# Indirect gathers issued in pairs that land before the next pair, all experts in one stage, and a combination shared by TensorE and VectorE

## The edit

Six things are done. (1) The 1024 gathers of the attention and the 98 of the last states go out two at a time, on two semaphores, and GpSimd waits until both have landed before it issues the next two. (2) All 49 pairs of experts run in the attention's stage, so the copy of the expert code inside the combination is gone; seven blocks instead of six are treated between pairs. (3) The combination has 14 slots instead of 10, four of them in memory that outlives the stages, and these four are loaded during the attention, behind the first block. (4) The gates are made in five parts (22, 22, 22, 22 and 10 tiles) instead of three. (5) About a quarter of the pairs of a part (half in the last) are still added up by VectorE; the others by TensorE, with diagonal matrices of the gates made by ScalarE, which also copies the sums out of PSUM. (6) Buffers of earlier stages are laid into memory that the later ones use, and the clearing of the states' tile moves ahead of the gathers of the attention. The diff, cut to its core (of the combination's SyncE block only what stands after the change):

```diff
-EARLY_PAIRS = 43
 TERMS = [0, 88, TILES]
 SPREAD_BEFORE = 22
 BLOCK = 128
 BLOCKS = GCOLS // BLOCK
 SPREAD_PAIR = 7
-BLOCK_PAIR = [11, 15, 21, 27, 33, 37]
+BLOCK_PAIR = [11, 15, 21, 27, 33, 39, 45]
+SLOTS = 14
+AHEAD = 4
+TOGETHER = 2
...
+        m.plan = keep("edge_plan", [P, 3 * ECOLS])
+        m.ns = m.plan[:, 0:TILES * STATE].rearrange("p (t c) -> p t c", c=STATE)
+        m.ys_ahead = keep("ys_ahead", [P, AHEAD, 2, EXPERTS, FEAT])
+        m.xs_ahead = m.plan[:, TILES * STATE:TILES * STATE + AHEAD * 2 * FEAT].rearrange(
+            "p (k t f) -> p k t f", t=2, f=FEAT)
...
-def late_experts(nc, sem, ctx, m, name, first, pairs):
...
+def load_pair(eng, m, i, k, y, x):
+
+    eng.dma_start(y, m.y_dram.rearrange("(t p) e f -> p t e f", p=P)[:, 2 * i:2 * i + 2, :, :]
+                  ).then_inc(m.s_load[k], 16)
+    eng.dma_start(x, m.x1_dram.rearrange("(t p) f -> p t f", p=P)[:, 2 * i:2 * i + 2, :]).then_inc(m.s_load[k], 16)
...
-        s_got = [sem(f"d_gathered{k}") for k in range(NBUF)]
+        s_got = [sem(f"d_gathered{k}") for k in range(TOGETHER)]
...
-            while i < EARLY_PAIRS:
+            while i < PAIRS:
...
@@ -1291,11 +1143,17 @@
                 sp.wait_ge(s_fin, b + 1)
                 sp.dma_start(state_rows[:, b * BLOCK:(b + 1) * BLOCK, :], got[:, b % NBUF, :, :]
                              ).then_inc(s_kept[b % NBUF], 16)
+                if b == 0:
+                    for e in range(EXPERTS):
+                        sp.wait_ge(s_st[e], 16 * AHEAD)
+                    for k in range(AHEAD):
+                        load_pair(sp, m, k, k, m.ys_ahead[:, k], m.xs_ahead[:, k])
...
                 spread(pool, m, t)
+            pool.memset(m.ns, 0.0).then_inc(s_clear, 1)
...
                 for j in range(BLOCK):
+                    n = b * BLOCK + j
+                    if n > 0 and n % TOGETHER == 0:
+                        for q in range(TOGETHER):
+                            pool.wait_ge(s_got[q], 16 * (n // TOGETHER))
                     pool.indirect_dma_start(got[:, k, j, 0:ROWF], None, m.row_dram,
                                             bass.IndirectOffsetOnAxis(
                                                 ap=m.src_sorted[:, b * BLOCK + j:b * BLOCK + j + 1], axis=0)
-                                            ).then_inc(s_got[k], 16)
-
+                                            ).then_inc(s_got[n % TOGETHER], 16)
+
+            pool.wait_ge(s_clear, 1)
...
-                v.wait_ge(s_got[b % NBUF], 16 * BLOCK * (b // NBUF + 1))
+                for q in range(TOGETHER):
+                    v.wait_ge(s_got[q], 16 * (BLOCK // TOGETHER) * (b + 1))
...
-        SLOTS = 10
-        ROUNDS = PAIRS // SLOTS
-        REST = PAIRS - ROUNDS * SLOTS
-
-        PART = [0, 2 * SLOTS, 4 * SLOTS, T]
+        PART = [0, 22, 44, 66, 88, T]
         PARTS = len(PART) - 1
-        ns = sb("ns", [P, T, STATE])
+        BY_VECTOR = [i for n in range(PARTS) for i in range(PART[n] // 2, PART[n + 1] // 2)
+                     if (i - PART[n] // 2) % (4 if n < PARTS - 1 else 2) == 0]
+        BY_TENSOR = [i for i in range(PAIRS) if i not in BY_VECTOR]
+        SUMS, DIAGS = 4, 3
+        ns = m.ns
...
+        ys_more = sb("ys", [P, SLOTS - AHEAD, 2, EXPERTS, FEAT])
+        xs_more = sb("xs", [P, SLOTS - AHEAD, 2, FEAT])
+        diag = sb("gate_diagonals", [P, DIAGS, 2, EXPERTS, P])
+        psum = [ctx.enter_context(nc.psum_tensor(f"f_sum{n}", [P, 2, FEAT], F32)) for n in range(SUMS)]
...
         @block.sync
         def _(sp):
+            for k in range(AHEAD, SLOTS // 2):
+                load_pair(sp, m, k, k, y_of(k), x_of(k))
             for n, a in enumerate((b_gat, gamma, beta)):
                 sp.dma_start(vec[:, n, :], a.rearrange("(o c) -> o c", o=1).to_broadcast([P, HE])).then_inc(s_c, 16)
+            for k in range(SLOTS // 2, SLOTS):
+                load_pair(sp, m, k, k, y_of(k), x_of(k))
+
+            def store(i):
+                k = i % SLOTS
+                if i in BY_VECTOR:
+                    sp.wait_ge(s_done_v, BY_VECTOR.index(i) + 1)
                 else:
+                    sp.wait_ge(s_done_t, BY_TENSOR.index(i) + 1)
+                if i == PAIRS - 1:
+                    sp.dma_start(out_t[:, T - 2, :], x_of(i)[:, 0, :]).then_inc(s_out[k], 16)
+                    sp.dma_start(out[FULL_TILES * P:NODES, :], x_of(i)[0:LAST_ROWS, 1, :]).then_inc(s_out[k], 16)
+                else:
+                    sp.dma_start(out_t[:, 2 * i:2 * i + 2, :], x_of(i)).then_inc(s_out[k], 16)
+
+            def refill(i):
+                k = i % SLOTS
+                sp.wait_ge(s_out[k], out0[k] + 16 * (i // SLOTS))
+                load_pair(sp, m, i, k, y_of(i), x_of(i))
+
+            for i in range(PAIRS):
+                store(i)
+                if 0 <= i - 2 < PAIRS - SLOTS:
+                    refill(i - 2 + SLOTS)
             for k in range(SLOTS):
+                sp.wait_ge(s_out[k], out0[k] + 16 * (len(range(k, PAIRS, SLOTS)) + (k == (PAIRS - 1) % SLOTS)))
...
-            pool.memset(ns[:], 0.0).then_inc(s_clear, 1)
-            pool.wait_ge(s_clear, 1)
             for part in range(PARTS):
                 for t in range(PART[part], PART[part + 1]):
+                    if t > 0 and t % TOGETHER == 0:
+                        for q in range(TOGETHER):
+                            pool.wait_ge(s_got[q], 16 * (t // TOGETHER))
                     pool.indirect_dma_start(ns[:, t, :], None, m.state_dram,
                                             bass.IndirectOffsetOnAxis(ap=m.last_pos[:, t:t + 1], axis=0),
-                                            bounds_check=GEDGES - 1, oob_is_err=False).then_inc(s_got[part], 16)
+                                            bounds_check=GEDGES - 1, oob_is_err=False).then_inc(s_got[t % TOGETHER], 16)
...
-            lane.scalar_pair(act, None, True)
-            for u in range(pairs):
-                lane.scalar_pair(act, u, u < pairs - 1, between[u])
-            lane.wait_stored(act, pairs)
+            def diagonals(j):
+                tile = 2 * BY_TENSOR[j]
+                if j >= DIAGS:
+                    act.wait_ge(s_mm, j - DIAGS + 1)
+                for t in range(2):
+                    for e in range(EXPERTS):
+                        q = act.activation(diag[:, j % DIAGS, t, e, :], m.ident[:], ACT.Identity,
+                                           scale=sc[:, tile + t, e:e + 1])
+                q.then_inc(s_dg, 1)
+
+            def out_of_psum(j):
+                act.wait_ge(s_mm, j + 1)
+                act.copy(x_of(BY_TENSOR[j]), psum[j % SUMS][:]).then_inc(s_done_t, 1)
+
+            def summed(n, start, stop):
+
+                first = sum(i < PART[n] // 2 for i in BY_TENSOR)
+                count = sum(i < PART[n + 1] // 2 for i in BY_TENSOR) - first
+                if start == 0:
+                    act.wait_ge(s_gates, n + 1)
+                for j in range(first + start, first + min(stop, count)):
+                    diagonals(j)
+                    if j > 0:
+                        out_of_psum(j - 1)
+
+            weights(0)
+            deviation(0)
+            gate(0)
+            for n in range(1, PARTS):
+                summed(n - 1, 0, 3)
+                weights(n)
+                summed(n - 1, 3, 5)
+                deviation(n)
+                summed(n - 1, 5, 7)
+                gate(n)
+                summed(n - 1, 7, PAIRS)
+            summed(PARTS - 1, 0, PAIRS)
+            out_of_psum(len(BY_TENSOR) - 1)
 
         @block.tensor
         def _(pe):
-            lane.tensor(pe, 0, PAIRS - LATE)
+            for j, i in enumerate(BY_TENSOR):
+                pe.wait_ge(s_in[i % SLOTS], loaded(i))
+                pe.wait_ge(s_dg, j + 1)
+                if j >= SUMS:
+                    pe.wait_ge(s_done_t, j - SUMS + 1)
+                for t in range(2):
+                    pe.matmul(psum[j % SUMS][:, t, :], m.ident[:], x_of(i)[:, t, :], start=True, stop=False)
+                    for e in range(EXPERTS):
+                        q = pe.matmul(psum[j % SUMS][:, t, :], diag[:, j % DIAGS, t, e, :], y_of(i)[:, t, e, :],
+                                      start=False, stop=(e == EXPERTS - 1))
+                q.then_inc(s_mm, 1)
 
         @block.vector
         def _(v):
@@ -1764,7 +1662,8 @@
                 per16 = lambda q: q[:, :, None].to_broadcast([P, b - a, HE])
                 row = lambda n: vec[:, n:n + 1, :].to_broadcast([P, b - a, HE])
                 has4 = m.has_edges[:, a:b, None].to_broadcast(n4)
-                v.wait_ge(s_got[part], 16 * (b - a))
+                for q in range(TOGETHER):
+                    v.wait_ge(s_got[q], 16 * len(range(q, b, TOGETHER)))
 
                 c.done(v.tensor_tensor(mxm[:, a:b, :], ns[:, a:b, ROWF:STATE], has4, ALU.mult))
                 c.done(v.tensor_tensor(mxm[:, a:b, :], mxm[:, a:b, :], one[:, 0, a:b][:, :, None].to_broadcast([P, b - a, HEADS]), ALU.add))
@@ -1821,32 +1720,26 @@
```

(167 more changed lines are left out.)

48 lines of the change are left out of this document (14 added, 34 removed).

## What the kernel has to compute

```python
x = x + gnn(layernorm(x), src, dst, edge_weight, W, b)        # weighted sums over 200,000 edges
y = layernorm(x)
h = (y @ W_gat).reshape(M, HEADS, NUM_EXPERTS)
e = leaky_relu(a_src[src] + a_dst[dst], 0.2)
ee = exp(e - segment_max(e, dst)[dst])
alpha = ee / (segment_sum(ee, dst)[dst] + 1e-16)
agg = segment_sum(h[src] * alpha[:, :, None], dst).reshape(M, 16) + b_gat
scores = layernorm(agg, gamma, beta).reshape(M, HEADS, NUM_EXPERTS).mean(1)
w = softmax(top_k(scores, 2))
for ei in range(NUM_EXPERTS):
    g = where(topk_i == ei, w, 0.0).sum(-1)
    hh = gelu(y @ W1[ei] + b1[ei])
    out = out + g[..., None] * (hh @ W2[ei] + b2[ei])
x = x + out
```

## The kernel as it stood

| what | of the kernel before |
|---|---|
| time of 3 runs | 6119.0 us (6118.09 to 6123.88) |
| the profiled execution | 6132.74 us, span 6131.0 us, mean granted clock of TensorE 0.721 |
| PE busy | 3420.9 us (56%), 13,477 instructions |
| DVE, ACT, POOL busy | 1929.8 us, 756.9 us, 2709.2 us |
| gathers of the attention, POOL L1307 | 1024 of 969 ns, idle before them 1264.9 us, of that 923.9 us until a state store landed |
| gathers of the last states, POOL L1710 | 98 of about 1 us, from 5741.3 to 5867.9 us |
| additions of the combination, DVE L1831 | 392 of 482 ns |
| DMA in the last of 40 slices | 324 GB/s |

### Profiler output for the unedited kernel

How to read it: one execution, slowest core, us unless ns; L and a number is a source line. 1 busy time by engine, 2 the same in 40 slices (tenths; PEclk the granted TensorE clock), 3 DMA queues, 4 the chain that set the end, 5 groups by cost and what they waited for, 6 DMA issues and landing times. The chain is left out here.

```text
span 6131.0 us, 57614 instructions
## 1 busy us (share of the span) xinstructions
PE 3420.9 (56%) x13477; PEld 2557.8 (42%) x13478; DVE 1929.8 (31%) x4962; ACT 756.9 (12%) x2073; POOL 2709.2 (44%) x2817
## 2 busy tenths in 40 slices
PE   0354445455556667677842225983556574839267
PEld 0233333334434445455621114862445363628145
DVE  5435354535453443422300000220102020202359
ACT  3100000000000111111210001220111110202122
POOL 4455535454435555555367772025424334250420
PEclk6666666666767787888965557985777686859578
DMA  6422222222222333233201111111111111111338
GB/s 220 128 81 76 78 57 76 65 77 62 74 62 79 88 89 91 86 93 89 74 27 18 13 11 27 46 48 19 38 27 41 25 44 20 49 20 52 121 138 324
DMA packets 289866, 437.42 MB, mean 71 GB/s; under 512 B 60488, under 2 KB 223539, under 8 KB 288563
## 3 DMA queue, kind: packets, MB, share of 16 engines
q0 software_dynamic: 114208, 216.64, 14.2%
q1 hardware_dynamic: 77503, 127.56, 5.8%
q10 hardware_dynamic: 98004, 91.50, 4.6%
HBM read 329.96 MB, written 105.97 MB: 71 GB/s over the span
## 5 line engine op out<-in xcount | busy, mean ns | idle before, releaser
L633 POOL DMA_INDIRECT rows<-feats,src_t x1500 | 1450.5, 967 | 1384.7 <-PE node_sums L792 799.1
L792 PE MATMUL node_sums<-rows,hot 128*128 x3904 | 1181.8, 460 | 719.5 <-issue 519.9
L1307 POOL DMA_INDIRECT got<-row_dram,src_sorted x1024 | 992.6, 969 | 1264.9 <-DMA state_dram<-got 923.9
L792 PEld LDWEIGHTS node_sums<-rows,hot 128*128 128x128 f32 x3904 | 859.5, 230 | 1011.7 <-issue 878.9
L1388 PE MATMUL d_hidden<-d_yt,w 128*128 128x256 f32 x2752 | 724.5, 402 | 571.1 <-issue 569.3
L1399 PE MATMUL d_expert<-w,hid 128*128 128x256 f32 x2752 | 722.6, 402 | 506.3 <-issue 505.1
L1388 PEld LDWEIGHTS d_hidden<-d_yt,w 128*128 128x128 f32 x2752 | 549.1, 201 | 718.2 <-issue 653.6
L1450 DVE TENSOR_TENSOR yo<-d_expert,b2r 128x512 f32<-128x512 f32 x172 | 119.0, 692 | 2239.3 <-remote 1186.2
L1399 PEld LDWEIGHTS d_expert<-w,hid 128*128 128x128 f32 x2752 | 552.0, 201 | 646.8 <-issue 579.8
L851 DVE TENSOR_SCALAR hot<-iota,rel,ew_t 128x128 f32<-128x128 f32 x1952 | 566.4, 362 | 92.0 <-issue 28.1
L1334 ACT ACTIVATE hid<-d_hidden,b1c 128x256 f32<-128x256 f32 x688 | 287.5, 471 | 2202.5 <-remote 1245.0
(11 more groups left out here) (310 smaller groups left out, 2462.1 us busy)
## 6 DMA issues: line engine op xcount, KB each, us to landing
ys<-y_dram SPq DMA_DIRECT2D x49, 1024.0 KB
y_dram<-yo ACTq DMA_DIRECT2D x172, 256.0 KB
rows<-feats,src_t POOLq DMA_INDIRECT x1500
got<-row_dram,src_sorted POOLq DMA_INDIRECT x1024
x_dram<-x ACTq DMA_DIRECT2D x98, 128.0 KB
xs<-x_dram SPq DMA_DIRECT2D x49, 256.0 KB
x_ring<-in_x ACTq DMA_DIRECT2D x97, 128.0 KB
state_dram<-got SPq DMA_DIRECT2D x8, 1536.0 KB, 5.1
```

The source lines that it names most:

```text
L633: pool.indirect_dma_start(rows[:, g % RING, j, :], None, feats, bass.IndirectOffsetOnAxis(ap=m.src_t[:, g * GT + j:g * GT + j + 1], axis=0 ...
L792: t = pe.matmul(psA[:, ds(((code >> 1) & 1) * 512, FEAT)], hot[:, r, j, :], rows[:, ds((code >> 2) & (RING - 1), 1), j, :], start=False, s ...
L1307: pool.indirect_dma_start(got[:, k, j, 0:ROWF], None, m.row_dram, bass.IndirectOffsetOnAxis(ap=m.src_sorted[:, b * BLOCK + j:b * BLOCK + j ...
```

## Forecast, written ahead of the run

Two serial stages bound the kernel: the attention's gathers, then the combination, set by gathers more than bytes. The attention's end near 5260 us plus 300 us of combination gave 5560 us, between 5420 and 5780 us.

## On the chip

New time over old: 0.9674, so faster.

The kernel after the change takes 5918.46 us (median of 8 runs, 5904.16 to 5936.91), the kernel before 6118.54 us beside it (8 runs, 6097.31 to 6125.51). The ratio is 0.9674, with a 95% interval of 0.9657 to 0.9692: 200 us or 3.3% faster, where 5560 us were forecast, in a range that ended at 5780 us. The profiled execution after has a span of 5926.4 us.

| stretch (from the traces) | before | after | forecast |
|---|---|---|---|
| attention, from its first gather to the first gather of the last states | 2526 us | 2366 us | 2044 us |
| of that, first to last start of the attention's gathers | 2256 us | 2322 us | 2000 us |
| combination, from there to the end | 390 us | 337 us | 300 us |

The account below looks back on a forecast made before the run.

Parts of the forecast that it names:

- back-to-back gathers stop TensorE, and that a landing wait frees it: Attention: two gathers in flight free TensorE; all 49 pairs of experts then fit, about 29 us each, 1420 us in all.
- the gathers alone would then set the stage: Attention: 512 pairs of gathers take about 2000 us, the last landing near 5215 us.
- The tail of the attention's stage: After the last gather lands, its block, carry and first row cost some 45 us; combination starts near 5260 us.
- a pair of gathers takes 3.9 us: Attention: 1.25 + 0.94 us of issue, some 1.4 us until landed, about 0.3 us to restart.
- 0.3 us to restart: Attention: after a pair has landed, restarting takes about 0.3 us of the pair's 3.9 us.
- the combination would take 300 us, set by its gathers: Last stage: 49 pairs of state gathers take 200 to 290 us, last gates, additions and stores some 50 us.
- pairs of 5.1 us, landing late behind the experts' stores, could make the kernel slower: Attention: late landings make it 2610 us long, the end about 6180 us; chance of a slower kernel 0.06.
- a single lone gather: Source of the 1.4 us landing: issued at 5729.91, busy 0.94 us, it released VectorE at 5732.29.

## Looking back

### Why the prediction was right in its direction and wrong in its size

**That back-to-back gathers stop TensorE, and that a landing wait frees it: right, and the main cause of the measured 3.3%.** Put into the kernel before alone, the wait for landing after each two of the attention's gathers gave a ratio of 0.9724 (0.9700 to 0.9747). The whole change without this one part gave 1.0149 (1.0126 to 1.0171); with it, 0.9674. With gathers back to back, one matmul is issued in 2.8 us inside a burst, and GpSimd waits 920 us for blocks that are treated late. With pairs, TensorE runs 16 matmuls in 3.62 us beside the gathers; its expert matmuls' idle time that nothing released falls from 1014 to 13 us, and VectorE waits 968 us for gathers. The stage shrinks from 2526 to 2366 us although it holds 49 pairs of experts instead of 43.

**That the gathers alone would then set the stage: right.** The tail of the attention's stage, behind its last gather, was forecast at some 45 us; from the start of the last gather (5544.9 us) to the combination's first gather (5589.2 us) it is 44 us.

**That a pair of gathers takes 3.9 us: wrong, and this step failed.** It was summed as 1.25 + 0.94 us of issue, 1.4 us to the landing and 0.3 us to restart. A pair took 4.54 us, and the stretch of the attention's gathers 2322 us instead of 2000 us: these 322 us are nearly all of the 358 us between forecast and result. The landing was sized nearly rightly: in the kernel after, the semaphore instruction ends 1.5 us behind the second gather's issue. The restart was not: it took 0.7 us, because the wait for the gather that lands last stands as an instruction of its own, and the next gather is taken up only when that has passed. The 0.3 us were an estimate for which the prediction shows no wait of GpSimd for a landing. With the two waits in the other order, and nothing else changed, the idle time before a pair fell from 2.2 to 1.7 us, a pair took 4.05 us, and the kernel 0.927 of the kernel before: the order of the waits is worth 0.49 of the 0.64 us that a pair took beyond the forecast. With one semaphore for both gathers a pair took 4.08 us. Pairs whose gathers landed without delay took 3.89 us in that run, the forecast's figure. The 0.15 to 0.2 us that remain in the mean are pairs that land or are issued more slowly, with up to 7.5 us of waiting in the kernel after; their cause was not isolated.

The Trainium skill, Perfetto Trace Analysis, section "DMA Instruction — SWDGE (GPSIMD)", says that a GpSimd DMA is decoded and put into a wait queue, where it waits for its semaphores; and that the profile's end of it is the end of writing descriptors, not of moving data. This case agrees: a gather that holds the last wait itself starts about 0.2 us after the landing (an estimate), against 0.7 us, and a landing comes 1.5 us behind the end shown.

**That the combination would take 300 us, set by its gathers: right in what sets it, 37 us short.** Pairs of its gathers were put at 4 to 6 us; 49 took 291 us, 5.9 us each, 4.5 us where hardly any loads run and up to 9.7 us beside them (from 5597.91 to 5607.63 us). The 46 us behind them were forecast as some 50 us. The stage went from 390 to 337 us, but with gathers back to back in the attention this came out at a loss: the attention's stage, with the six pairs of experts that had left the combination, was some 134 us longer than before. With the landing wait they fit into time in which TensorE was waiting for gathers: the stage took 2357 us with 43 pairs of experts and 2366 us with 49.

**That pairs of 5.1 us, landing late behind the experts' stores, could make the kernel slower: the right number to fear, for another reason.** Pairs came out longer mostly by the restart and not by late landings. The pair's time was the number on which the forecast hung most, 512 us of the end for each microsecond of it, and it came from a single lone gather. A range that ended at 5780 us allowed it to be 4.3 us.

**Why back-to-back gathers stop TensorE stays open.** In the trace before, a burst that began at 4081.97 us left TensorE at full pace until 4098 us, 13 gathers later; only then the issue gaps begin (start, length, instruction, idle time before it):

```profile
4081.97 0.94 POOL L1307 DMA_INDIRECT got<-row_dram,src_sorted  x1 [345.11 <-DMA state_dram<-got]
...
4093.23 3.62 PE L1388 MATMUL d_hidden<-d_yt,w 128*128 128x256 f32 x16
4096.69 1.53 PE L1399 MATMUL d_expert<-w,hid 128*128 128x256 f32 x6
4099.04 0.47 PE L1399 MATMUL d_expert<-w,hid 128*128 128x256 f32 x1 [0.82 <-issue]
...
4106.81 1.31 PE L1399 MATMUL d_expert<-w,hid 128*128 128x256 f32 x2 [2.21 <-issue]
```

With a wait for landing after every four gathers TensorE stayed free in the stretches read, and the kernel took 0.882 of the kernel before. With a wait after every sixteen it was stopped, and the ratio was 1.015, although the last of the sixteen landed without delay, so a pile of unfinished gathers that would delay it is ruled out. Whether an unbroken run of some dozen gathers or a mean pace between 1.4 and 1.8 us a gather is what matters, no run here tells apart, nor what it is that TensorE lacks then.

### What to carry to other kernels

Where an engine shows long "issue" gaps without a releaser, look at what another engine issues without pause in that stretch, here indirect gathers: with the rest of this change, a wait for landing after every two gave 3.3%, after every four 12% (one run), and after every sixteen (one run), as without any, a loss of 1.5%. When a loop waits for a landing at each turn, its time is landing plus restart, and the restart depends on which wait is carried by the next instruction: let the wait that ends last be that one, or use one wait for the full count of all gathers in flight. A forecast that multiplies one latency by 512 needs this latency from the same engine and kind of wait, or a range as wide as it is unsure.

### What was not expected of the hardware

- The order of two waits ahead of an indirect gather moves GpSimd's restart from 0.7 to about 0.2 us (an estimate) after the landing: 4.54 against 4.05 us a pair. The Trainium skill, DMA: Bandwidth & Descriptors, section "Why a DMA increments its semaphore by 16 and not by 1", advises a semaphore for each transfer in flight; these runs show that this has a price where the wait written last is for the gather that lands last (4.54 us a pair), and none that shows in the other order (4.05 us, against 4.08 us with one semaphore).
- Sixteen gathers in a row with a pause of 2.1 to 2.3 us cost the stage as much as no pause (2639 against 2660 us), four in a row do not (1856 us).
- The stop sets in late and ends late. In the burst read it came 16 us after the first gather. With groups of four behind an unbroken burst of other gathers, TensorE was back at full pace some 45 us after the first group began (3133.77 to 3179 us); with pairs the gaps were gone after 17 us (3223.2 to 3240.56 us).
